# One loop for time mixing and router: mixes folded into weight matrices, quotient from a ScalarE seed, stores per batch

**Profiler page.** One profiled execution on the slowest core, in us unless ns is written; L12 is line 12 of the kernel. 1 busy time (PEld: TensorE's weight loads), 2 busy tenths in 40 slices (PEclk: granted clock), 3 DMA queues, 4 the chain that ended last, 5 costly groups with the idle time before them and its releaser, 6 DMA issues. The chain is left out here.

```text
span 2436.5 us, 29745 instructions
## 1 busy us (share of the span) xinstructions
PE 1672.2 (69%) x10214; PEld 970.2 (40%) x10214; DVE 1559.1 (64%) x3345; ACT 1295.1 (53%) x1183; POOL 392.9 (16%) x385
## 2 busy tenths in 40 slices
PE   4578888888797979766346676766774666556555
PEld 4323333333333434221245555655652333333355
DVE  2737474747475656521476767667634999999774
ACT  0099999999999999998121122211212222222032
POOL 0123231313131313211111101111010111111000
PEclk9799999999999989998667666666676888777766
DMA  3200000000000000000200000000000000000040
GB/s 123 86 1 1 1 1 2 1 2 1 2 1 2 1 2 1 1 1 1 67 1 1 6 7 7 7 6 1 7 1 18 0 0 0 0 0 0 0 138 1
DMA packets 30740, 30.49 MB, mean 13 GB/s; under 512 B 2516, under 2 KB 29824, under 8 KB 30592
## 3 DMA queue, kind: packets, MB, share of 16 engines
q1 hardware_dynamic: 30592, 28.57, 3.9%
HBM read 20.08 MB, written 8.49 MB: 12 GB/s over the span
## 5 line engine op out<-in xcount | busy, mean ns | idle before, releaser
L375 ACT ACTIVATE a_TP<-SC 128x2048 f32<-128x2048 f32 x288 | 564.9, 1961 | 115.2 <-PE SC L481 115.1
L381 ACT ACTIVATE a_TP<-a_TP 128x2048 f32<-128x2048 f32 x288 | 576.2, 2002 | 0.0
L503 PE MATMUL OB<-a_TP,a_VA 128*17 128x512 f32 (+3 forms) x3072 | 324.9, 520 | 4.2 <-POOL a_TP L350 4.2
L350 POOL TENSOR_SCALAR_AFFINE_SELECT a_TP<-a_TP 128x512 f32<-128x512 f32 x256 | 190.2, 761 | 715.1 <-ACT a_TP L381 715.1
L481 PE MATMUL SC<-a_QT,a_KT 64*128 64x512 f16 (+3 forms) x1536 | 184.7, 342 | 173.1 <-ACT a_TP L375 171.3
L481 PEld LDWEIGHTS SC<-a_QT,a_KT 64*128 64x128 f16 x1536 | 53.3, 96 | 399.4 <-ACT a_TP L375 371.1
L1411 PE MATMUL t_BK<-t_XK,t_WT 128*128 128x512 f32 x128 | 75.6, 756 | 107.5 <-DVE t_XK L1514 107.5
L432 PE MATMUL AUX<-a_WQKV,a_HT 128*128 128x512 f32 x256 | 125.2, 615 | 4.9 <-DVE a_VR L669 3.8
L700 DVE COPY a_OS<-OB 128x512 f32<-128x512 f32 x64 | 44.0, 687 | 124.5 <-PE OB L503 123.6
L967 POOL TENSOR_TENSOR r_H<-r_H,r_ROWS 128x2048 f32<-128x2048 f32 x8 | 36.0, 4504 | 504.8 <-PE r_BK L994 504.8
L503 PEld LDWEIGHTS OB<-a_TP,a_VA 128*17 128x17 f32 x3072 | 62.0, 98 | 137.4 <-issue 106.7
(11 more groups left out here) (291 smaller groups left out, 3417.1 us busy)
## 6 DMA issues: line engine op xcount, KB each, us to landing
X<-in_L_attn_x_dram SPq DMA_DIRECT2D x8, 1024.0 KB, 5.4
out_dram<-X SPq DMA_DIRECT2D x1, 8192.0 KB, 26.2
wmod<-in_L_wmod_dram SPq DMA_DIRECT2D x2, 1536.0 KB, 7.9
r_ROWS<-mod_dram SPq DMA_DIRECT2D x8, 384.0 KB, 6.4
r_N<-in_L_ffn_W_dram SPq DMA_DIRECT2D x2, 640.0 KB
r_NQ<-in_L_ffn_W_qkv_dram SPq DMA_DIRECT2D x1, 768.0 KB
r_N<-in_L_ffn_W_dram SPq DMA_DIRECT2D x1, 682.0 KB
a_Z<-in_L_attn_w_q_dram SPq DMA_DIRECT2D x1, 256.0 KB, 2.8
```

The costliest lines, as they stand in the source:

```text
L350: last_mask = nc.gpsimd.affine_select(out=t, in_=t, compare_op=ALU.is_ge, fill=0.0, base=0, pattern=[[0, 4], [1, P]], channel_multiplier=-1)
L375: nc.scalar.activation(TP[:, u % NTP], SC[:], ACT.Tanh, scale=1.0 / (50.0 * DK ** 0.5 * SPLIT_SCALE ** 2)).then_inc(s_th, 1)
L381: nc.scalar.activation(t, t, ACT.Exp, scale=50.0).then_inc(s_ex, 1)
L503: last = nc.tensor.matmul(OB[m % 2][32 * j:32 * j + DK + 1, to:to + n], VA[:, i, 4 * q + j, :], TP[:, u % NTP, j, at:at + n], start=(i == ...
```

**Old kernel.**

| what | value |
|---|---|
| time, median of 3 runs | 2439.1 us (2434.63 to 2439.27) |
| profiled execution: own time, span | 2438.72 us, 2436.5 us |
| busy over the span | PE 69%, DVE 64%, ACT 53%, POOL 16% |
| loads of the time mixing's columns issued from | 1840.2 us |
| first projection of time mixing starts | 1875.3 us |
| first statistics of the expert layer start | 2323.2 us |
| 2200 to 2250 us: PE, DVE, ACT busy of 50; granted TensorE clock | 30.37, 47.06, 12.31 us; 0.81 |
| 2375 to 2400 us: PE, DVE, ACT busy of 25; granted clock | 17.82, 15.90, 12.93 us; 0.70 |
| one ACT operation 128x512 from PSUM: into HT with scale and shift; EK or TH | 0.78 us; 0.59 us |
| one ACT operation 128x2048 | 1.96 us |

**Reference program.**

```python
h = _layernorm(x) * (1 + ca) + sa
x = x + ga * _L1_attn_ref(h, ...)
h = _layernorm(x) * (1 + cb) + sb
x = x + gb * _L1_ffn_ref(h, ...)

# _L1_attn_ref: time mixing
xx = jnp.pad(x, ((0, 0), (1, 0), (0, 0)))[:, :-1]        # the token before
xk = x * time_mix_k + xx * (1 - time_mix_k)              # xv, xr alike
k = xk @ Wk.T;  v = xv @ Wv.T;  sr = sigmoid(xr @ Wr.T)
# _wkv: ew = exp(-exp(time_decay)), eu = exp(time_first), per channel; ek = exp(k), ekv = ek * v
out_t = (eu * ekv_t + a) / (eu * ek_t + b)
a, b = ew * a + ekv_t, ew * b + ek_t
return (sr * out) @ Wo.T

# _L1_ffn_ref: router; an expert works only while its count is at most cap = 1280
probs = softmax(h @ gate_w.T); top2_w, top2_idx = top_k(probs, 2)
counts = bincount(top2_idx); keep = counts <= cap
...
```

**Patch.** The two loops become one, `time_mixing_and_experts`. `staggered` gets a flag `begun`, since the first steps of batch 0 are placed by hand among the loads.

- GpSimd's difference and VectorE's three mixes go. Each weight matrix is scaled once by the mix (`WM[0]`) and once by one minus the mix (`WM[1]`), and each projection multiplies HT by the one and HT shifted by a token by the other, into the same bank: four matmuls to a bank instead of two.
- The reciprocal goes. ScalarE takes 1/sqrt of the denominator and squares it; one Newton step and the products with the numerator and the gate run on VectorE over 2048 elements at a time.
- The sum with X is written to XN and stored to DRAM batch by batch, instead of one store of 8 MB. The second normalization isn't applied to the tokens: XN is transposed as it is, the logits use centred, scaled gate weights, and the row scale and shift are applied once to all logits after the loop. Statistics of XN are taken in the loop.

```diff
-def staggered(eng, front, back, early=()):
+def staggered(eng, front, back, early=(), begun=False):
...
-    for _, step in early:
-        step(0, 0)
+    if not begun:
+        for _, step in early:
+            step(0, 0)
...
+        WM = [sb(f"WM{v}", [P, 3, 2, D]) for v in S2]
+        SA_ = [sb(f"SA{s}", [P, 2, T + 1]) for s in S2]
+        SB_ = [sb(f"SB{s}", [P, 2, T + 1]) for s in S2]
+        TH = [Z[s][:].rearrange("p (h i) c -> p h (i c)", h=2) for s in S2]
+        REC = [SB_[s][:, :, 1:T + 1] for s in S2]
+        XN = [EKV[s][:].rearrange("p h (i c) -> p (h i) c", c=D) for s in S2]
...
+                with sp.Fori(0, B // 2) as j:
+                    for n in S2:
+                        sp.wait_ge(s["x_new"], 2 * j + n + 1)
+                        sp.dma_start(xo[:, bass.ds((2 * j + n) * NT, NT), :], XN[n]).then_inc(s["stored%d" % n], 16)
...
+                def project(m, name, before):
+                    def half(o):
+                        def step(n, b):
+                            if before:
+                                pe.wait_ge(s[before], 2 * b + o + 1)
+                            else:
+                                pe.wait_ge(s["h"], b + 1)
+                            for c in range(2):
+                                for v in range(2):
+                                    for h in range(2):
+                                        last = nc.tensor.matmul(BK[n][2 * o + c][:, :], WM[v][:, m, h, o * P:(o + 1) * P],
+                                                                HT[n][:, h, 1 - v + c * 512:1 - v + (c + 1) * 512],
+                                                                start=(v == h == 0), stop=(v == h == 1))
+                            last.then_inc(s[name], 1)
...
+                def x_t(n, b):
+                    pe.wait_ge(s["x_new"], b + 1)
+                    for h in range(2):
+                        for i in range(NT):
+                            last = nc.tensor.transpose(BK[n][2 * h + i // 4][:, (i % 4) * P:(i % 4 + 1) * P],
+                                                       XN[n][:, i, h * P:(h + 1) * P], ident[:])
+                    last.then_inc(s["xT"], 1)
+
+                def logits(n, b):
+                    pe.wait_ge(s["xT_out"], b + 1)
...
+                staggered(pe, [(.1, k(0)), (.2, k(1)), (.3, v(0)), (.4, v(1)), (.6, r(0)), (.7, r(1))],
+                          [(.5, project_out), (.8, x_t), (.85, logits)],
+                          [(.9, wo_t), (.95, lambda n, b: z_t(n, b, s))], begun=True)
...
+                def wo_out(n, b):
+                    act.wait_ge(s["woT"], b + 1)
...
+                def root(n, b):
+                    act.wait_ge(s["denominator"], b + 1)
+                    nc.scalar.activation(REC[n], EK[n][:], ACT.Abs_reciprocal_sqrt).then_inc(s["root"], 1)
+
+                def seed(n, b):
+                    act.wait_ge(s["root"], b + 1)
+                    nc.scalar.activation(REC[n], REC[n], ACT.Square).then_inc(s["seed"], 1)
+
+                def x_t_out(n, b):
+                    act.wait_ge(s["xT"], b + 1)
+                    for h in range(2):
+                        for c in range(2):
+                            last = nc.scalar.activation(HT[n][:, h, 1 + c * 512:1 + (c + 1) * 512], BK[n][2 * h + c][:, :],
+                                                        ACT.Copy)
+                    last.then_inc(s["xT_out"], 1)
...
+                staggered(act, [(.1, exp_k(0)), (.2, exp_k(1)), (.5, tanh_r(0)), (.55, tanh_r(1)), (.7, root), (.75, seed)],
+                          [(.6, x_t_out)],
+                          [(.3, z), (.4, scale_wo), (.8, wo_out), (.9, h)], begun=True)
...
+                def gated(n, b):
+                    dve.wait_ge(s["tanh_r"], 2 * b + 2)
+                    dve.wait_ge(s["numerator"], b + 1)
+                    nc.vector.scalar_tensor_tensor(out=EKV[n][:], in0=TH[n], scalar=1.0, in1=EKV[n][:], op0=ALU.add,
+                                                   op1=ALU.mult).then_inc(s["gated"], 1)
...
+                def error(n, b):
+                    dve.wait_ge(s["seed"], b + 1)
+                    nc.vector.tensor_tensor(EK[n][:], EK[n][:], REC[n], ALU.mult).then_inc(s["error"], 1)
+
+                def refined(n, b):
+                    dve.wait_ge(s["error"], b + 1)
+                    nc.vector.scalar_tensor_tensor(out=REC[n], in0=EK[n][:], scalar=-2.0, in1=REC[n], op0=ALU.add,
+                                                   op1=ALU.mult).then_inc(s["refined"], 1)
+
+                def y(n, b):
+                    dve.wait_ge(s["refined"], b + 1)
+                    dve.wait_ge(s["gated"], b + 1)
+                    nc.vector.tensor_tensor(EK[n][:], REC[n], EKV[n][:], ALU.mult).then_inc(s["y"], 1)
...
+                staggered(dve, [(.2, exp_kv(0)), (.25, exp_kv(1)), (.5, scan(0, SB_, EK, "scanned_b")),
+                                (.52, scan(1, SB_, EK, "scanned_b")), (.55, with_bonus(SB_, EK, "denominator", "scanned_b")),
+                                (.6, scan(0, SA_, EKV, "scanned_a")), (.65, scan(1, SA_, EKV, "scanned_a")),
+                                (.8, with_bonus(SA_, EKV, "numerator", "scanned_a"))],
+                          [(.01, gated), (.02, error), (.03, refined), (.04, y), (.4, add_x), (.75, logits_out), (.9, stats2)],
+                          [(.1, lambda n, b: mean(dve, n, b, s, 0))], begun=True)
...
```

More of the change, by code:

```diff
@@ L1320, in _, with time_mixing_and_experts @@
                           [(.75, mean)])
-def time_mixing(nc, sem, g, w):
+def time_mixing_and_experts(nc, sem, g, w, wx, out):
     with ExitStack() as st:
@@ L1584, in expert_layer @@
-def expert_layer(nc, sem, g, w, out):
-    with ExitStack() as st:
-        def sb(name, shape, dtype=F32):
-            return st.enter_context(nc.sbuf_tensor("e_" + name, shape, dtype))
-        S2 = range(2)
-        NTT = B * NT
-        GN, GW = sb("GN", [NE, D]), sb("GW", [P, 2, NE])
-        ONES, PREF = sb("ONES", [P, P]), sb("PREF", [P, NE])
-        ST, MV = [sb(f"ST{s}", [P, NT, 6]) for s in S2], [sb(f"MV{s}", [P, NT, 2]) for s in S2]
-        RL = [sb(f"RL{s}", [P, 4, NT]) for s in S2]
-        Z = [sb(f"Z{s}", [P, NT, D]) for s in S2]
-        HT = [sb(f"HT{s}", [P, 2, T]) for s in S2]
+        SA_ = [sb(f"SA{s}", [P, 2, T + 1]) for s in S2]
@@ L1604, in expert_layer @@
         RED = sb("RED", [P, NTT])
+        RS = [sb(f"RS{n}", [P, NTT]) for n in range(3)]
         CNT, KEEP, ANY = sb("CNT", [P, NE]), sb("KEEP", [P, NE]), sb("ANY", [P, 1])
@@ L1612, in expert_layer @@
         X, ident, MOD = g["X"], g["ident"], g["MOD"]
-        s = {n: sem("e_" + n) for n in ("stored", "constants", "gate_loaded", "gateT", "gateT_out", "free", "mean", "z_low",
-                                        "z", "zT", "h", "logits", "shifted", "exp", "counted", "counts", "flag")}
+        s = {n: sem("t_" + n) for n in (
+            "columns_loaded", "weights_loaded", "wo_loaded", "gate_loaded", "zero", "constants", "omc", "decay", "eu_ew", "half",
+            "weightsT", "weights_mixed", "gateT", "gateT_out", "gate_scaled", "gate_means", "gate_centred",
+            "free", "mean", "z", "wo_scaled", "woT", "woT_out", "zT", "h", "k", "exp_k", "v", "exp_kv", "r", "tanh_r",
+            "scanned_b", "scanned_a", "denominator", "numerator", "root", "seed", "gated", "error", "refined", "y",
+            "projected", "x_new", "stored0", "stored1", "xT", "xT_out", "logits", "logits_out", "stats2", "stats2_in", "stats2_mid",
+            "shifted", "exp", "counted", "counts", "flag")}
@@ L1618, in expert_layer @@
         xo = out.rearrange("b (i p) c -> p (b i) c", p=P)
-        def z_t(pe, n, b, sm):
-            pe.wait_ge(sm["z"], b + 1)
-            if sm is s:
-                pe.wait_ge(s["z_low"], b + 1)
-            for h in range(2):
-                for i in range(NT):
-                    last = nc.tensor.transpose(BK[n][2 * h + i // 4][:, (i % 4) * P:(i % 4 + 1) * P],
-                                               Z[n][:, i, h * P:(h + 1) * P], ident[:])
-            last.then_inc(sm["zT"], 1)
@@ L1631, in z_rows, with early_batch @@
[L1631 to L1649 removed]
+        def early_batch(b):
+            return isinstance(b, int) and b < 2
@@ L1706, in _ @@
             def _(pe):
+                pe.wait_ge(s["weights_loaded"], 48)
+                for m in range(3):
+                    for h in range(2):
+                        for o in range(2):
+                            last = nc.tensor.transpose(BK[1][m][:, h * D + o * P:h * D + (o + 1) * P],
+                                                       WN[:, m, o, h * P:(h + 1) * P], ident[:])
+                last.then_inc(s["weightsT"], 1)
                 pe.wait_ge(s["gate_loaded"], 16)
                 for h in range(2):
-                    last = nc.tensor.transpose(BK[0][0][:, h * NE:(h + 1) * NE], GN[:, h * P:(h + 1) * P], ident[0:NE, 0:NE])
```

(184 more changed lines are left out.)

340 lines of the change are left out of this document (79 added, 261 removed).

**After the run.** Run time went up by 0.86%.

The kernel became slower: 2457.45 us (median of 4 runs, 2456.54 to 2462.03) against 2437.97 us for the kernel before (4 runs). The ratio is 1.0086, with a 95% interval of 1.0068 to 1.0103: about 20 us. The span of the profiled execution rose from 2436.5 to 2454.7 us.

What follows compares the result with a forecast made beforehand. The prediction took TensorE, run in one order with unfilled waits, to replace VectorE as the limit, at about 71 us a batch. The sum was 2439 + 47 for eight batches - 8 at the ends = 2478 us, range 2440 to 2508.

Steps and rivals of the forecast that it cites:

- the doubled products: Projections on TensorE: each doubles, so k, v and r become about 16.4 + 14.1 + 14.1 us a batch.
- VectorE stops being the limit: Time mixing: 13.1 us of reciprocal a batch leaves VectorE, and the mixes with it, so it no longer sets the pace.
- The period: Merged loop: about 71 us a batch, 5.9 over the 65.2 of the two loops, 47 over eight batches.
- k and v: First two projections of a batch on TensorE: 16.4 us after a long idle stretch, then 14.1 us.
- r: Third projection of a batch on TensorE, doubled: 14.1 us.
- project-out: Output projection of a batch on TensorE: 7.2 us.
- transposes of x and of z: Two sets of transposes a batch on TensorE: 3.7 us each.
- logits and Wo's transposes: Expert part of a batch on TensorE: logits 3.8 us, small Wo transposes 0.6 us.
- waits: logits, Wo's copy, k: TensorE waiting for ScalarE: copies before logits 2.7, Wo's copy behind root and square 1.5, copies into HT before k 3.3 us.
- The ends: First and last batch: earlier first projection and expert layer's own start saved, last chain exposed; 8 us net saved.
- The way to the other side: TensorE keeps full clock through short waits, root, square, copies hide, shorter last batch: period 64 us, near 2425 us; faster 0.16.

**Why the prediction was right on the direction, and where its size was off.**

The prediction said that the kernel would become slower by 39 us, to 2478, because TensorE would take over as the limit; it became slower by 20, to 2457.

**The main cause: the doubled products.** Folding the token mix into two weight matrices doubles k, v and r from 6.9 to 13.7 us each, 20.6 us a batch, on the engine that then sets the pace. With the second product of each projection left out, the changed kernel took 2293.95 us instead of 2457.45: 163.5 us, or 20.4 for each of the eight batches, so nothing of the doubling is hidden in the changed kernel. With the doubled weights alone put into the kernel before, the time rose by 57.5 us, from 2439.68 to 2497.21, and the distance between batches of the time mixing from 55.0 to 61.45. There TensorE had waited up to 14 us a batch for VectorE's mixes; of the 20.6 us some 14 went into time that TensorE had idled or run slow, and 6.45 were added. The rest of the change gave back 39.8 of the 57.5 us, which leaves the kernel about 18 us slower by these medians. By the Trainium skill (FP8 and Floating Point Precision, TensorE Precision Notes) a true float32 product makes four passes through the array. The trace agrees: a float32 matmul is two instructions of 0.43 us for 512 columns at 2.4 GHz, which is four steps for each column.

**VectorE stops being the limit: right.** It was busy for 213 of 411 us in the merged loop. Putting the reciprocal back, 54 us more of VectorE work in that stretch, moved the time by 5.5 us only (2462.96), and the mean distance of batches by 0.1 (68.5 against 68.4); what it moved lies in the first and the last batch. The relief of VectorE was real, 171 us of busy time. Its share from the mixes ended TensorE's waits for VectorE, but the doubled products used that time up; its share from the reciprocal bought nothing in the loop, since there VectorE was no longer what TensorE waited for.

**The period: right in kind, 2.6 us too long.** The prediction put about 71 us for a merged batch; 68.4 were measured, against 65.2 for the two loops before. Over eight batches 2.6 us are 21 us, which is about the whole of the miss. The terms compare like this, measured from start to start as the mean of six batches (the 16 transposes of x by their own length):

| term, us a batch | predicted | measured |
|---|---|---|
| k and v | 16.4 + 14.1 | 29.5 |
| r | 14.1 | 13.7 |
| project-out | 7.2 | 6.9 |
| transposes of x and of z | 3.7 + 3.7 | 1.9 + 3.7 |
| logits and Wo's transposes | 3.8 + 0.6 | 5.6 + 1.1 |
| waits: logits, Wo's copy, k | 2.7 + 1.5 + 3.3 | 2.2 + 0.7 + 3.0 |

The largest single misses cancel, which is luck: the transposes that follow on r run at the full clock, 1.9 us for 16, and the logits behind them fall to half clock, 5.6 us. What was left over were the projections and project-out, 1.7 us too long together, as they were counted with the tail of the last matmul and with a longer slow start of k, and the three waits, 1.5 us too long. The largest of these was Wo's copy, put at 1.5 us behind square root and square; in the loop these end within the logits and do not hold it up. Wo's transposes took 0.5 us more than put.

**The ends: right.** The span grew by 18.2 us; eight batches of 3.2 us more are 25.6, so by difference the ends gave back 7.4 (8 were put). The first projection starts at 1861.65 us instead of 1875.3, and the last batch's chain from the logits of its neighbour through Newton step, project-out and statistics takes some of that back: TensorE idles 15.4 us in it ahead of the last project-out.

**The way to the other side** was described in the prediction as short waits through which TensorE keeps its clock, with root, square and copies hidden, and a period of 64 us. In the loop of the changed kernel square root and square were hidden behind the logits; the copies were not, and the clock fell. With the transposes of the new x put between the two halves of r, and square root and square behind the copies into HT, the period was 63.9 us and the time 2420.65 us, 0.8% faster than the kernel before (ratio 0.9923, 0.9904 to 0.9942), though z's transposes and the start of k still ran at half clock. So the step from 2457 to 2421 us is order alone, with the same instructions. In the loop, 27 us over six batches, the 2.2 us wait ahead of the logits is gone and the logits behind it take 3.6 to 4.3 instead of 5.6 to 5.9 us. In the first batch, 6.9 us, the wait for Wo's copy falls from 6.4 to 1.2 us; with square root and square gone altogether, in the run with the reciprocal, the first batch gained the same and the loop nothing.

**The clock** is a part of every batch. It was granted at 1.00 through the projections, the transposes of x and the first microsecond of the logits, at 0.50 for the rest of the logits and z's transposes, and at 0.50 again until k had run for some 4 us, with a rise to about 0.9 in the wait ahead of k in some batches. Against rows at 1.00 this costs some 6 us a batch, an estimate: z's transposes 3.7 for 2.0, Wo's 1.1 for 0.6, k and v 29.5 on the mean for 27.6, and the logits 5.6 for 3.5. The rows at 1.00 are from the run with the new order: its first batch and, for the logits, its loop. The Trainium skill (TensorE: Matmul & The Clock Gate, HAM oscillation) describes a kernel that waits between bursts of matmuls and begins each burst slow again. The trace agrees in that the long logits, the slow transposes of z and the slow start of k come back in each of the six batches; it differs in that the clock fell about 1 us after the logits had begun and not in the wait of 2.2 us ahead of them.

What stays open: the shares of the 39.8 us that the rest of the change gave back were not measured one by one. The quotient's part is small: with the reciprocal put back the kernel took 5.5 us more. What remains lies in the single loop, the dropped second normalization and the earlier start, which were not run apart.

**What to carry to other kernels.**

Moving work from a busy engine to an idle one pays only up to the idle time per batch: here some 14 us of lost time were bought out with 20.6 us of float32 products. Before folding an elementwise step into weights, add up the receiving engine's whole chain for a batch, in its fixed order and with the waits between its stages. Where one engine sets the pace, look for a stage whose result another engine must copy, and put other matmuls between the two: here the wait of 2.2 us went, and the logits behind it took 3.6 to 4.3 us instead of 5.6 to 5.9.

**What was not expected of the hardware.**

- The 16 transposes of a batch took 1.91 us at a granted clock of 1.00 and 3.68 us at 0.50. Those of the kernel before that the prediction counted with, 3.7 us, ran at the low level (0.50 from 2380.5 to 2384.2 us).
- The clock did not fall in the waits alone. It stayed at 1.00 through waits of 1.2 and 2.9 us, with 16 transposes between them, in the first batch of the run with the new order. In the changed kernel it stayed at 1.00 through a wait of 2.2 us and fell 1 us into the logits behind it; without that wait the logits ran at 1.00 for all of their 3.5 us in the batch shown.
- A table load of 1.28 us stands ahead of each square root on ScalarE and another ahead of the exponentials that follow: each batch pays two. The Trainium skill (ScalarE: Activation LUTs, What ACT_TABLE_LOAD costs) gives about 1283 ns for a load, as measured here, and 2.66 us with the drain. ScalarE in order of time shows no drain beside the load:

```profile
2107.07 2.07 ACT L1645 ACTIVATE t_HT<-t_BK 128x512 f32<-128x512 f32 x4 [0.66 <-PE t_BK L1540]
2109.16 1.28 ACT L1635 ACT_TABLE_LOAD   x1
2110.45 1.91 ACT L1635 ACTIVATE t_SB<-t_EK 128x2048 f32<-128x2048 f32 x1
2112.39 1.91 ACT L1639 ACTIVATE t_SB<-t_SB 128x2048 f32<-128x2048 f32 x1
```

The copies end at 2109.14, the load begins at 2109.16 and the square root at 2110.45: this switch cost 1.3 us, all of it beside the logits.
